# Last attention group by halves with one pow, 18 early tiles chosen inside steps 12 to 14, first expert's weights split in the routing's waits

### What is the reference?

```python
mod = (_silu(L0_c) @ L0_wmod).reshape(L0_c.shape[0], 6, 1, -1)
sa, ca, ga, sb, cb, gb = ...                      # ga, gb kept away from zero
h = _layernorm(x) * (1 + ca) + sa
x = x + ga * attention(h)
h = _layernorm(x) * (1 + cb) + sb
x = x + gb * experts(h)

# attention(x): q, v = x @ Wq.T, x @ Wv.T;  lam = sigmoid(beta)
state = _ema_scan(lam, v)                         # state[t] = lam * state[t-1] + v[t]
y = layernorm(q * state) * ln_gamma + ln_beta
return (y * silu(x @ Wg.T)) @ Wo.T

# experts(x): T = 4096 tokens, D = 256, F = 1024, E = 8, K = 2, capacity 1229
gate_vals, exp_idx = jax.lax.top_k(softmax(xt @ Wg + bg), K)
# position of each (choice, token) in its expert's buffer by a running count; over capacity is dropped
h = gelu(einsum('ecd,edf->ecf', buf, W1) + b1)
ye = einsum('ecf,efd->ecd', h, W2) + b2
out = sum over the two choices of ye * gate
```

### Which lines change?

1. The last group (15) takes the variance plus epsilon on VectorE and only the pow on GpSimd; VectorE normalizes y in place of ScalarE. From z on, the gate product, the high and low parts and the output product go by halves (the two blocks of 128 channels). The second layer norms of groups 14 and 15 take their roots in the same way. The last output product goes to another PSUM bank and stands ahead of the logits of group 12.
2. The early choice takes 18 tiles in place of 24 and stands in steps 12 to 14; the late choice takes 14 tiles in place of 8. The choice's tiles move to another place in SBUF.
3. The first expert's weights are no longer split in steps 7 to 14. ScalarE casts both W1 and W2 behind the exponentials; VectorE subtracts W1 behind the first expert's token numbers, ahead of the one-hot blocks 1 to 7, and W2 behind the first rows' low part, with the tables behind that.
4. The loads of the second expert's weights wait for the first two gathered tiles, and ScalarE casts its W2 one chunk later. Spinning matmuls differ in number, size and bank.

```diff
-    TA = TILES - 4 * TG
+    TA = TILES - 7 * TG
...
+        sel = ExitStack()
+        rt = {n: sb(f"rt_{n}", [P, TILES, E], F32, sel) for n in ("eq", "sc", "lg2")}
+        rm = {n: sb(f"rm_{n}", [P, TILES], F32, sel) for n in ("m1", "i1", "m2", "i2", "dl", "ex", "se")}
+        OH = sb("OH", [P, J, E], BF16, sel)
+        sel.close()
         xg0 = sb("xg0", [P, ET, DR])
...
@@ sync @@
-            load_weights(1)
             for part, ts in enumerate(GATE_PARTS):
...
+            sp.wait_ge(s_first, 16 * FIRST)
+            load_w1(1)
+            load_w2(1)
...
@@ gpsimd @@
+            def last_root(n, kind, g):
+                k = KIND[kind]
+                pool.wait_ge(s_ve, n)
+                if kind == "y":
+                    pool.wait_ge(s_yn, TG * (g - 1))
+                pool.tensor_tensor(rs[g % 2][:, k], ve[g % 2][:, k], neghalf[:, k], ALU.pow).then_inc(s_root, 1)
...
+                if s == GROUPS - 1:
+                    last_root(1, "y", s)
                 rstds(s)
...
-            rstds(GROUPS)
-            rstds(GROUPS + 1)
+            last_root(2, "h", GROUPS - 2)
+            last_root(3, "h", GROUPS - 1)
...
@@ scalar @@
+            def last_z_hi():
+                g = GROUPS - 1
+                need(act, s_o, g - 1)
+                for k in range(KD):
+                    act.wait_ge(s_lz, k + 1)
+                    act.activation(zghi[g % 2][:, k, :], zg[g % 2][:, k, :], ACT.Copy).then_inc(s_lzhi, 1)
...
-                if 7 <= s < 9:
-                    first_w1_hi(s - 7)
-                if 9 <= s < 11:
-                    first_w2_hi(s - 9)
...
-            y_normed(GROUPS - 1)
             h2_turned(GROUPS - 4)
             y_affine(GROUPS - 1)
-            z_hi(GROUPS - 1)
+            last_z_hi()
...
                 act.activation(rm["ex"][:, ts], rm["dl"][:, ts], ACT.Exp).then_inc(s_exp, 1)
+            for i in range(KD):
+                first_w1_hi(i)
+            for i in range(2):
+                first_w2_hi(i)
...
-                    if c == 0 and not last:
+                    if c == (1 if first else 0) and not last:
                         w2_hi(e + 1)
...
@@ tensor @@
+            def last_outputs():
+                g = GROUPS - 1
+                q, b = g % 2, g // GPB
+                pe.wait_ge(s_gate, GROUPS)
+                for t in range(TG):
+                    ts = slice(t * P, (t + 1) * P)
+                    for k in range(KD):
+                        if t == 0:
+                            pe.wait_ge(s_lzhi, k + 1)
+                            pe.wait_ge(s_lzlo, k + 1)
+                        pe.matmul(bank(BG)[:, t, :], zghi[q][:, k, ts], wohi[:, b, k, :], start=(k == 0), stop=False)
...
-            spin_attention(8, BX)
+            spin_attention(7, BX)
             turn_yn(GROUPS - 1)
+            spin_attention(1, BX)
             outputs_of(GROUPS - 2)
+            last_outputs()
             logits(GROUPS - 4)
-            pe.wait_ge(s_gate, GROUPS)
-            spin_attention(2)
-            outputs_of(GROUPS - 1)
             turn_h2(GROUPS - 3)
-            spin_attention(2)
+            spin_attention(3, BY)
             logits(GROUPS - 3)
-            spin_attention(3)
+            spin_attention(4, BY)
...
-                    pe.matmul(psum[:, BG, :], W1hi[:, 0, 0:P], W1hi[:, 0, 0:512], start=True, stop=True)
-
-            pe.wait_ge(s_w1hi, 1)
-            spin(6)
+                    pe.matmul(psum[:, BY, 0:P], ident[:], ident[:], start=True, stop=True)
+
+            spin(8)
...
-            spin(12)
+            spin(16)
...
@@ vector @@
-                if 8 <= s < 12:
-                    first_w1_lo((s - 8) // 2, s % 2)
-                if 12 <= s:
-                    first_w2_lo(s - 12)
+                if s == GROUPS - 4:
+                    best(GATE_PARTS[0], 0)
+                if s == GROUPS - 3:
+                    first_of_best(GATE_PARTS[0], 0)
+                if s == GROUPS - 2:
+                    best(GATE_PARTS[0], 1)
...
             means("y", GROUPS - 1)
+            variance("y", GROUPS - 1)
             gated(GROUPS - 2)
+            last_y_normed()
             z_lo(GROUPS - 2)
-            select(GATE_PARTS[0], 0)
-            first_w2_lo(3)
-            gated(GROUPS - 1)
+            last_gated()
+            last_z_lo()
             residual(GROUPS - 2)
-            z_lo(GROUPS - 1)
             h_stats(GROUPS - 2)
             means("h", GROUPS - 2)
-            last_centred(GROUPS - 2)
+            variance("h", GROUPS - 2)
             residual(GROUPS - 1)
             h_stats(GROUPS - 1)
             means("h", GROUPS - 1)
+            variance("h", GROUPS - 1)
+            last_centred(GROUPS - 2)
             last_shifted(GROUPS - 2)
             last_centred(GROUPS - 1)
             last_shifted(GROUPS - 1)
             logits_in(GROUPS - 4)
             logits_in(GROUPS - 3)
-            select(GATE_PARTS[0], 1)
+            first_of_best(GATE_PARTS[0], 1)
             logit_delta(GATE_PARTS[0])
...
             token_numbers(2, slice(0, ET))
+            for k in range(KD):
+                first_w1_lo(k)
             for n in range(1, J // JC):
                 others(n)
...
-                    tables()
+                    for i in range(2):
+                        first_w2_lo(i)
                     for k in range(KD):
                         v.wait_ge(s_thi, k + 1)
                         v.tensor_tensor(hTlo[:, k, at(o, c, FIRST * P)], psum[:, 6 + k, FIRST * P:n],
                                         f32(hThi[:, k, at(o, c, FIRST * P)]), ALU.subtract).then_inc(s_tlo, 1)
+                    tables()
                     return
```

More of the change, by code:

```diff
@@ L90, in adaln_block @@
         NC = E * ET
+        sel = ExitStack()
[3 more added lines that the diff above has]
+        sel.close()
         xg0 = sb("xg0", [P, ET, DR])
         srt = ExitStack()
-        rt = {n: sb(f"rt_{n}", [P, TILES, E], F32, srt) for n in ("eq", "sc", "lg2")}
-        rm = {n: sb(f"rm_{n}", [P, TILES], F32, srt) for n in ("m1", "i1", "m2", "i2", "dl", "ex", "se")}
-        OH = sb("OH", [P, J, E], BF16, srt)
         JC = 8
@@ L264, in adaln_block @@
         s_rs = sem("rstd")
+        s_ve, s_root = sem("last_variances"), sem("last_roots")
+        s_lz, s_lzhi, s_lzlo = (sem(n) for n in ("last_zg_part", "last_zg_hi_part", "last_zg_lo_part"))
         s_h2a, s_h2v = sem("last_h2_part"), sem("last_h2")
@@ L433, in _, with load_w1, load_w2 @@
                     sp.dma_start(b2r[:], b2.partition_broadcast(P)).then_inc(s_b2, 16)
-            def load_weights(e):
+            def load_w1(e):
+                sp.wait_ge(s_w1hi, KD * e)
+                sp.wait_ge(s_w1lo, KD * e)
+                sp.dma_start(W1raw[:], w1[e].rearrange("(k p) f -> p k f", p=P)).then_inc(s_w1, 16)
+            def load_w2(e):
                 sp.wait_ge(s_w2hi, WP * e)
@@ L447, in _ @@
                 sp.dma_start(rows_t[:, ts, 2 * D:], gates[:, ts, :]).then_inc(s_gateout, 16)
+            sp.wait_ge(s_first, 16 * FIRST)
+            load_w1(1)
+            load_w2(1)
             for e in range(2, E):
-                load_weights(e)
+                load_w2(e)
+                load_w1(e)
             for c, (t0, n, _) in enumerate(CHUNKS):
@@ L516, in rstds @@
                 r = s % 2
-                kinds = [n for n, g in (("x", s + XS), ("y", s), ("h", s - HS)) if has(g)]
+                kinds = [n for n, g in (("x", s + XS), ("y", s), ("h", s - HS)) if has(g) and (n, g) != ("y", GROUPS - 1)]
                 a, b = KIND[kinds[0]], KIND[kinds[-1]] + 1
@@ L522, in rstds @@
                     need(pool, s_xn, TG * (s + 1))
-                if has(s):
+                if "y" in kinds:
                     pool.wait_ge(s_mv["y"], TG * (s + 1))
@@ L528, in rstds @@
                 hold(pool)
[L529 to L532, removed]
+                pool.tensor_scalar(ve[r][:, ks], mv[r][:, ks, :, 1], EPS, None, ALU.add).then_inc(s_rs, 1)
+                pool.tensor_scalar(nm[r][:, ks], mv[r][:, ks, :, 0], -1.0, None, ALU.mult).then_inc(s_rs, 1)
                 pool.wait_ge(s_rs, rstd_done(s, 2))
@@ L600, in _ @@
                 gate_pairs(part)
-            pool.wait_ge(s_gidx, 1)
             for r in range(2):
                 pool.wait_ge(s_h2out[r], 16 * (GROUPS // 2))
+                pool.wait_ge(s_x1c[r], 16 * (GROUPS // 2))
             pool.wait_ge(s_gbout, 16 * GROUPS)
+            pool.wait_ge(s_zero, 16)
             pool.wait_ge(s_gateout, 16 * 2)
+            pool.wait_ge(s_gidx, 1)
             def gather(e, o, c):
@@ L643, in expert @@
                         scatter(e - 1, NCH - 1)
-            for r in range(2):
-                pool.wait_ge(s_x1c[r], 16 * (GROUPS // 2))
-            pool.wait_ge(s_zero, 16)
             for c in range(NCH):
@@ L735, in first_w1_hi @@
                 act.wait_ge(s_w1, 16)
-                act.wait_ge(s_wo, 3 * B)
-                act.wait_ge(s_modps, 2)
```

(86 more changed lines are left out.)

3 lines of the change are left out of this document (removed).

### Where does the old version spend its time?

One profiled execution on the slowest core, in us unless ns is written; L12 is line 12 of the kernel. 1 busy time (PEld: TensorE's weight loads), 2 busy tenths in 40 slices (PEclk: granted clock), 3 DMA queues, 4 the chain that ended last, 5 costly groups with the idle time before them and its releaser, 6 DMA issues.

```text
span 612.1 us, 11801 instructions
## 1 busy us (share of the span) xinstructions
PE 566.5 (93%) x4156; PEld 535.7 (88%) x4157; DVE 458.3 (75%) x1083; ACT 270.0 (44%) x485; POOL 340.3 (56%) x360
## 2 busy tenths in 40 slices
PE   3878999999885899999999999999999999999993
PEld 2767989999764799899999989989989989998993
DVE  1788889998889687786777688876679765786643
ACT  3646688767423554252334262444234423244200
POOL 5249787877743716545545657455565653442333
PEclk9999999999996999999999999999999999999998
DMA  7447362352272726634734755664484652332222
GB/s 244 138 113 246 116 234 87 104 167 77 96 232 28 200 69 135 153 61 80 206 87 78 187 135 90 161 148 79 95 227 78 156 137 47 73 75 27 27 28 35
DMA packets 54322, 72.76 MB, mean 119 GB/s; under 512 B 9064, under 2 KB 45804, under 8 KB 54000
## 3 DMA queue, kind: packets, MB, share of 16 engines
q0 software_dynamic: 17488, 31.16, 26.1%
q1 hardware_dynamic: 35936, 39.16, 20.2%
q10 hardware_dynamic: 832, 1.58, 0.8%
HBM read 47.84 MB, written 24.04 MB: 117 GB/s over the span
## 4 chain that ended last, share of the span: by engine, by line
PE 61%; DVE 9%; issue 1%; ACT 1%; DVEq 0%; ACTq 0%
PE psum L337 19%; PE psum L339 19%; PE psum L338 19%; PE psum L1070 3%; DVE glo L1607 2%; DVE W1lo L1590 1%; DVE ghi L1605 1%; DVE ohlo L1491 1%; PE psum L950 1%; DVE ohcp L1502 1%; DVE yu L1575 1%; DVE oheq L1499 1%; ACT hThi L819 0%; PE psum L894 0%; PE psum L972 0%
## 5 line engine op out<-in xcount | busy, mean ns | idle before, releaser
L631 POOL DMA_INDIRECT out<-yb,sidx x77 | 122.3, 1588 | 174.3 <-DVE yb L1579 144.1
L828 ACT ACTIVATE g<-psum,b1c 128x512 f32<-128x512 f32 (+2 forms) x168 | 101.9, 612 | 125.8 <-PE psum L339 121.6
L337 PE MATMUL psum<-W2hi,ghi 128*128 128x256 f32 (+1 forms) x536 | 151.8, 283 | 0.7 <-DVE yu L1575 0.7
L339 PE MATMUL psum<-W2hi,glo 128*128 128x256 f32 (+1 forms) x536 | 151.5, 283 | 0.0
L338 PE MATMUL psum<-W2lo,ghi 128*128 128x256 f32 (+1 forms) x536 | 151.2, 282 | 0.0
L337 PE MATMUL psum<-hThi,W1hi 128*128 128x384 f32 (+3 forms) x344 | 120.2, 349 | 1.8 <-DVE hTlo L1546 1.5
L338 PE MATMUL psum<-hTlo,W1hi 128*128 128x384 f32 (+3 forms) x344 | 117.7, 342 | 0.0
L339 PE MATMUL psum<-hThi,W1lo 128*128 128x384 f32 (+3 forms) x344 | 117.7, 342 | 0.0
L616 POOL DMA_INDIRECT xg<-token_rows,gidx x80 | 90.8, 1135 | 33.6 <-issue 33.0
L1607 DVE TENSOR_TENSOR glo<-g,ghi 128x512 fp32r<-128x512 f32 (+2 forms) x168 | 100.8, 600 | 5.8
L337 PEld LDWEIGHTS psum<-W2hi,ghi 128*128 128x128 f32 (+1 forms) x536 | 101.1, 189 | 1.5 <-DVE yu L1575 1.3
(11 more groups left out here) (182 smaller groups left out, 971.8 us busy)
## 6 DMA issues: line engine op xcount, KB each, us to landing
W1raw<-w SPq DMA_DIRECT2D x8, 1024.0 KB, 5.4
W2raw<-w SPq DMA_DIRECT2D x8, 1024.0 KB, 5.8
X<-x SPq DMA_DIRECT2D x16, 256.0 KB, 3.4
out<-x SPq DMA_DIRECT2D x16, 256.0 KB, 2.2
token_rows<-GB SPq DMA_DIRECT2D x16, 256.0 KB, 3.0
token_rows<-h SPq DMA_DIRECT2D x16, 256.0 KB, 2.4
out<-zeros SPq DMA_DIRECT2D x1, 1280.0 KB, 5.8
xg<-token_rows,gidx POOLq DMA_INDIRECT x80, 3.8
```

What stands on the lines that cost most here:

```text
L337: eng.matmul(dst, lh, rh, start=(i == 0), stop=False)
L339: mm = eng.matmul(dst, ll, rh, start=False, stop=(i == n - 1))
L631: pool.indirect_dma_start(out=out, out_offset=bass.IndirectOffsetOnAxis(ap=sidx[:, e, t:t + 1].bitcast(U32), axis=0), in_=yb[:, t, :], in_ ...
L828: act.activation(g32[m % NG][:, 0:n], psum[:, m % 4, 0:n], ACT.Gelu_apprx_tanh, bias=b1c[:, e, m:m + 1]).then_inc(s_gelu, 1)
```

### How fast was the old version?

| | us |
|---|---|
| median of 3 runs | 615.24 |
| lowest and highest | 613.38, 615.53 |
| the profiled execution's own time | 613.9 |
| its span in the trace | 612.1 |

### Did it help?

Change in run time: +0.39%.

| | before | changed |
|---|---|---|
| median of 20 runs, us | 615.53 | 617.14 |
| lowest and highest, us | 613.38, 617.96 | 614.89, 620.5 |
| the profiled execution's own time, us | 613.9 | 616.73 |
| its span, us | 612.1 | 614.9 |

The ratio is 1.0039, 95% interval 1.0024 to 1.0054: by it the change makes the kernel 2.4 us slower (1.5 to 3.3). The two medians alone lie 1.6 us apart and the means 2.2. The runs of the changed kernel also lie further apart. Eight of its 20 lie above 618 us, where the kernel before has none of its 20, and one of its 23 in each of the three later series of runs. All ratios leave out executions in the slow state, of which there was one: 718.88 us at a mean clock of 0.749, for the changed kernel with W1lo behind the one-hots.

A forecast was written before the change was run, and what follows sets the result against it. Bounds: the last attention group's serial tail, then VectorE in the routing, then TensorE behind 202 us. Sum: 615.24 - 2.6 + 0.5 + 2.36 - 0.7 = 614.8 us, with 614.6 likeliest; range 611.6 to 616.8.

The forecast's parts named there:

- Last group: Serial tail of the last attention group: statistics to residual cut from 10.6 to about 7.9 us, last logits 2.6 us earlier.
- Routing: Two W1lo subtractions on VectorE ahead of seven of eight one-hot blocks delay the first expert: all 2.36 us paid.
- Inside the attention: Attention steps: 5.5 us leave VectorE and 4.2 ScalarE, but TensorE is busy 19.57 of 20.00 us; 0.7 us gained.
- Late choice: Choice behind the last logits: 14 tiles in place of 8, 0.05 us more on each of about ten steps; 0.5 lost.
- The strongest way to slower: TensorE, idle 2.4 us more between one-hot blocks, gets the low clock at the first expert: 2 to 4 us, ending at 618.
- The 0.12: Whole kernel: the chance given to the change being slower by over 0.5%.
- Base of the sum: Whole kernel: the starting time of 615.24 us, to which the forecast's gains and losses were applied.

The follow-up runs named there:

- the split alone: Kernel before with only the first expert's weight split moved out of the steps into the routing's waits, W1lo ahead of the one-hots; 0.9980 of the kernel before.

### Why was the prediction wrong?

It said 614.6 us, with a range of 611.6 to 616.8, and most likely no difference beyond 0.5%. The kernel takes 617.14 us, above the range, and 1.0039 of the kernel before, which is slower clear of noise though within 0.5%. Two costs make the measured outcome. VectorE's two subtractions of W1lo, the low part of the first expert's W1, cost 3.1 us ahead of the one-hot blocks (moved behind the blocks, the changed kernel took 0.9989 of the kernel before in place of 1.0039). The wait of TensorE ahead of the last group's output product, 1.52 and 0.31 us, costs 2.5 us (with four spinning matmuls in it the kernel took 0.9999). Each of the two figures is uncertain by about 1.4 us, an estimate from the intervals of the ratios. Either alone cancels the slowdown. The first was in the forecast with 2.36 us; the second was not, and what the forecast counted there as a gain of 2.6 us was a loss. The new order of the last group as a whole costs 2.3 us (1.0039 against 1.0001 with the old order and all else changed).

Marks below are counted from the attention's second scan on VectorE, which comes ahead of every changed instruction; "counts" are the scans in which VectorE counts positions behind the choice.

**Last group, forecast 2.6 us earlier at the last logits: the step that failed.** From the end of the last y statistics to the residual of group 15 the forecast said 10.6 to 7.9 us, and it is 9.0; that VectorE's own queue then limits was right, and it takes more than was counted. To the last logits only 0.72 us are left of 2.6 (18.88 to 18.16 us from the start of the statistics). And this small gain is not the new tail's own: with the old tail, and only the weights' work taken out of it, that stretch takes 17.67 us, and 17.44 with the new choice besides, so the new tail loses 0.72. Two things were missed.

- The last logits wait for group 14 before group 15, since TensorE turns and multiplies them in that order. VectorE's new order puts group 14's residual behind group 15's gate product and low part: 137.82 us behind the second scan, where the old tail without the weights' work has it at 136.71. The residual of group 15 does come 0.7 us earlier than with that tail (139.85 against 140.53), but it isn't what the end waits for: from the last step of group 14's layer norm to the last logits lie 5.88 us and 5.84, and that step comes 0.52 us later. The centring of group 14 and a variance also stand on VectorE now between the residual of group 15 and this step. The halves are no loss: with wholes the residual of group 14 came 0.52 us later still.
- TensorE's wait ahead of the last output product got longer. The old order had the logits of group 12 and two spins between the last two output products and waited 1.42 us in the kernel before, and 0.95 with the weights' work taken out; the new order waits 1.52 and 0.31. How a gap there can cost is seen in one profiled execution of 622.87 us, of the changed kernel with the last group in wholes (each operation once on 512 columns, not twice on 256): its gap is 2.90 us, the low clock (0.50) lasts from there to the end of the tail, and the last logits come 6.8 us later than in the profile of the changed kernel. That the changed kernel's own runs above 618 us lose their time in the same way was not seen in a profile. It rests on their lower mean granted clock (0.969 to 0.980, the other runs 0.979 to 0.988) and on the kernel with the gap filled, where no run exceeds 617.14 us. Why the kernel before, with 1.42 us of wait and a clock of 0.62 behind it, has no such group of runs stays open. The Trainium skill, page "TensorE: Matmul & The Clock Gate", Part 1, says that the clock gate throttles by default and that activity releases it, and that the number of slow matmuls at the start of a kernel varies from run to run. The starts agree with the latter: the first group's projections start 0.11 us apart in one profile and 0.21 in the other. With the former the 622.87 us profile agrees only in part, and there the measurement decides: the clock fell at the gap, but it read 0.50 through 16 us in which TensorE was busy all the time.

**Routing, forecast 2.36 us lost: right in mechanism, somewhat too small in size.** From the counts to the first product it takes 24.32 us in place of 21.57, so 2.75. The move of W1lo alone is worth 3.1 us in time on the changed kernel and 2.0 on the kernel with the old tail. The one-hot products on TensorE run at the low clock behind the gap and end 1.4 us behind ScalarE's last copy, where they ended 0.8 behind it before.

**Inside the attention, forecast 0.7 us: twice as much.** The last scan comes 1.43 us earlier, counted from the second scan. TensorE, busy 19.57 of 20.00 us, still had waits there, and now it is busy 19.90; with only the weights' split moved the last scan comes 1.49 us earlier, so it is this part of the change that gains. The splits that left VectorE's steps are seven of 0.68 us, 4.8 us and not the forecast's 5.5; the eighth, of 1.23 us, stood in the last group's stretch. That the choice in steps 12 to 14 costs no more than the split it replaces was right in the trace: the last scan differs by 0.04 us with and without it.

**Late choice, forecast 0.5 us lost: right in the trace.** From the last logits to the counts it takes 4.56 in place of 3.99 us. In time the choice costs 1.3 us over the split alone (1.0001 against 0.9980), with an uncertainty as large; whether it is more in time than in the profile, and why, stays open.

**The strongest way to slower** named the low clock, at the gap between the one-hot blocks, at 2 to 4 us. The place was wrong: twelve matmuls there raised the clock from 0.50 to 0.94 of full speed in that stretch and the kernel still took 1.0045. That the wait in the last group costs 2.5 us, within the same bounds, is chance. The 0.12 were given to slower by over 0.5%, which the measured 0.39% is not.

**Base of the sum.** The forecast started from 615.24 us, the median of three runs; over 20 runs it is 615.53, so 0.3 of the miss is the base. The two profiles differ by 2.8 us of span, and 1.74 of it arose ahead of any changed instruction. The first projections started 0.11 us apart in the one and 0.21 apart in the other, and in seven other executions of variants without spins at the start the second scan came at 27.15 to 28.53 us, where the profile of before had 26.10. Taken at face value, the profiles alone would have blamed the wrong place.

### What carries over to other kernels?

Before work is moved into an engine's wait, see whether the wait is ahead of or behind what the next stage is released by: the same 2.4 us of subtractions were free behind the one-hot blocks (21.57 us from the counts to the first product, as in the kernel before) and cost 2.0 to 3.1 us ahead of them. Take a change of several parts apart: with only the weights' split moved, these subtractions behind the blocks, and the old tail and choice kept, the kernel took 0.9948, 3.2 us faster than before. When the order of a tail of short dependent steps is changed, follow the item that the last step needs first, not the one that is latest, and look at every wait that TensorE gains, since its clock can stay low behind it in some runs only. Judge by the spread of the runs as well as by one profile, and count two profiles from a mark ahead of the change.

### What did the runs show of the hardware?

- Runs of one kernel on one core fell into two groups that go with TensorE's clock. In the changed kernel with wholes in its last group, nine of 12 runs lie at 614.7 to 618.1 us and three at 621.5 to 623.3, the latter with a mean granted clock of 0.968 to 0.971 where the others have 0.978 to 0.984. In the one of these that was profiled the clock read 0.50 from 168 to 184 us while TensorE was busy 8.00 of 8.00 us twice.
- At the start the granted clock reads 1.00 between 17 and 20 us in both profiles, while the matmuls of 256 columns start 0.11 us apart in one and 0.21 in the other. Where the record reads 0.50, in the profile of 622.87 us, such matmuls also start 0.21 us apart, so at the start the distance tells the clock and the record doesn't. With 36 small matmuls ahead of the first work it was 0.11.
- Two halves of a subtraction on VectorE took 1.6 times as long as one whole while GpSimd multiplied and added: 1.84 us for two of 256 columns in the changed kernel, where one of 512 took 1.13 in the kernel before, 1.15 in the changed kernel with wholes, and 0.68 when GpSimd was in its small steps. The Trainium skill, page "SBUF — State Buffer", section "SBUF: two separate sides", says that an operation of VectorE with two inputs in SBUF and one of GpSimd that reads SBUF exclude each other for the whole instruction. The trace fits this: each half took 0.94 to 0.97 us, more than the whole took undisturbed, which reads as one wait for each instruction. In the kernel with wholes GpSimd was busy too, from 165.07 to 166.93 us, all through the 1.15 us, so by these two profiles the cut itself costs 0.69 us.

Timeline of the changed kernel, VectorE and GpSimd in that stretch:

```profile
161.07 0.68 DVE L1361 TENSOR_TENSOR zglo<-zg,zghi 128x512 fp32r<-128x512 f32 x1
...
162.91 1.65 POOL L571 TENSOR_TENSOR xn<-xn,MB 128x256 f32<-128x256 f32 x2
...
163.90 1.84 DVE L1418 TENSOR_TENSOR zglo<-zg,zghi 128x256 fp32r<-128x256 f32 x2
...
164.73 1.60 POOL L581 TENSOR_TENSOR h<-xn,MB 128x256 f32<-128x256 f32 x2 [0.17 <-POOL xn L571]
```
